# A two-layer graph network with segment maxima on one core: the store of a chunk in seven parts, and another split of the message rows over three engines

**Profile.** One profiled execution on the slowest core, in us unless ns is written; L12 is line 12 of the kernel. 1 busy time (PEld: TensorE's weight loads), 2 busy tenths in 40 slices (PEclk: granted clock), 3 DMA queues, 4 the chain that ended last, 5 costly groups with the idle time before them and its releaser, 6 DMA issues. The chain is left out here.

```text
span 7215.2 us, 159841 instructions
## 1 busy us (share of the span) xinstructions
PE 4286.0 (59%) x13988; PEld 2786.3 (39%) x13988; DVE 5533.9 (77%) x50892; ACT 6060.2 (84%) x59868; POOL 5386.0 (75%) x5705
## 2 busy tenths in 40 slices
PE   5666656666656665665665555556565555555554
PEld 4444444444444443444453333333333333333333
DVE  6888888888888888888547777777777777777773
ACT  5989998888888888888259899889889999998970
POOL 5777777777777777777677777777777777777776
PEclk9666666666666666666656666666666666666665
DMA  3343333333333433333333333333333343333333
GB/s 112 99 106 103 103 98 106 96 106 101 101 103 98 105 97 105 100 102 104 88 75 98 106 104 98 105 106 99 103 105 103 99 106 104 98 105 106 98 108 101
DMA packets 469372, 732.86 MB, mean 102 GB/s; under 512 B 300624, under 2 KB 313508, under 8 KB 436244
## 3 DMA queue, kind: packets, MB, share of 16 engines
q0 software_dynamic: 180960, 278.32, 18.6%
q1 hardware_dynamic: 277528, 426.43, 18.4%
q10 hardware_dynamic: 9756, 17.95, 0.8%
HBM read 397.01 MB, written 322.05 MB: 100 GB/s over the span
## 5 line engine op out<-in xcount | busy, mean ns | idle before, releaser
L454 POOL DMA_INDIRECT rows<-msg_table,ids x5451 | 5155.4, 946 | 1689.9 <-issue 1671.0
L290 ACT COPY pick_t<-feat_t 96x1 f32 x58976 | 5774.8, 187 | 663.7 <-issue 618.7
L290 DVE COPY pick_t<-feat_t 96x1 f32 x43296 | 3125.9, 141 | 1039.7 <-issue 666.6
L606 PE MATMUL bank<-w_blocks,attr_t 128*128 128x384 f32 (+1 forms) x3500 | 1933.0, 645 | 2739.9 <-DVE run L1039 2021.4
L606 PEld LDWEIGHTS bank<-w_blocks,attr_t 128*128 128x128 f32 (+1 forms) x3500 | 797.4, 258 | 3558.0 <-DVE run L1039 1997.8
L1039 DVE SCALAR_TENSOR_TENSOR run<-run,pen,bank 128x96 f32<-128x96 f32 x6250 | 1893.7, 303 | 307.5 <-PE bank L609 231.6
L609 PE MATMUL bank<-rows,ident 128*128 128x384 f32 (+1 forms) x3008 | 1482.4, 583 | 0.0
L609 PEld LDWEIGHTS bank<-rows,ident 128*128 128x128 f32 x3008 | 756.4, 252 | 618.4 <-issue 396.1
L992 DVE TENSOR_TENSOR hot<-iota_bank,node_p 128x1125 bf16<-128x1125 f32 x375 | 462.5, 1233 | 0.4
L616 PE MATMUL bank<-w_msg,pick_t 96*128 96x96 f32 x1598 | 419.8, 398 | 0.0
L996 DVE TENSOR_TENSOR hot<-iota_bank,node_j 128x900 bf16<-128x900 f32 x375 | 379.9, 1013 | 0.0
(11 more groups left out here) (97 smaller groups left out, 831.1 us busy)
## 6 DMA issues: line engine op xcount, KB each, us to landing
run_rows<-run SPq DMA_DIRECT2D x248, 1200.0 KB
attr<-in_edge_attr SPq DMA_DIRECT2D x250, 400.0 KB
rows<-msg_table,ids POOLq DMA_INDIRECT x5451, 2.5
msg_table<-msg_out ACTq DMA_DIRECT2D x40, 234.4 KB
out<-msg_out ACTq DMA_DIRECT2D x20, 234.4 KB
rows<-in_x SPq DMA_DIRECT2D x20, 210.0 KB
msg_out<-in_x SPq DMA_DIRECT2D x20, 210.0 KB
ids<-in_src SPq DMA_DIRECT2D x250, 12.5 KB
```

The source lines that it names most:

```text
L290: ins = copy(pick_t[:, c, at + n:at + n + 1], feat_bytes[:, bass.ds(address - feat_at, 4)].bitcast(F32))
L454: pool.indirect_dma_start(out=rows[:, c, t * D:(t + 1) * D], out_offset=None, in_=table, in_offset=bass.IndirectOffsetOnAxis(ap=ids[:, c, ...
L606: pe.matmul(to, attr_t[0:n * DE, c, g * P:(g + 1) * P], w_blocks[layer][0:n * DE, 0:n * D], start=True, stop=False)
```

**Starting point.**

| | before |
|---|---|
| time, median of 3 runs | 7220.33 us (7219.34 to 7220.56) |
| profiled execution: its time, its span | 7216.9 us, 7215.2 us |
| TensorE matmul busy | 4286.0 us (59%) |
| VectorE busy | 5533.9 us (77%) |
| ScalarE busy | 6060.2 us (84%) |
| GpSimd busy | 5386.0 us (75%) |
| granted TensorE clock, mean | 0.669 |
| DMA | 469372 packets, 732.86 MB |

**Computes.**

```python
def _egnn_conv(x, src, dst, edge_attr, W_msg, W_edge, W_root, b):
    msg = x[src] @ W_msg + edge_attr @ W_edge
    agg = jax.ops.segment_max(msg, dst, num_segments=x.shape[0])
    agg = jnp.where(jnp.isneginf(agg), 0.0, agg)
    return agg + x @ W_root + b

h = jnp.maximum(_layernorm(x, axis=-1), 0.0)
c1 = leaky_relu(_egnn_conv(h, src, dst, edge_attr, W1_msg, W1_edge, W1_root, b1))
c2 = leaky_relu(_egnn_conv(c1, src, dst, edge_attr, W2_msg, W2_edge, W2_root, b2))
return x + c2
```

**Change tried.** The store of a chunk's running maxima becomes seven stores, one a quad, each issued once its columns are made; the special split of the last chunk's store goes. POOL_COLUMNS, the pattern of gathered columns by chunk, becomes 22, 22, 22, 22, 21 in layer 1 (it was 22 throughout) and 21, 22, 21 in layer 2 (it was 22, 21); the last two chunks of a layer keep 25. A chunk with 22 gathered columns leaves 384 picks, one with 21 leaves 512. VectorE makes 160 of them in layer 1 (it was 144) and 224 in layer 2 (it was 208), ScalarE the rest: 240 a chunk before in layer 1, 224 or 352 after (249.6 on average); 176 or 304 before in layer 2 (240), 160 or 288 after (245.3).

```diff
-POOL_COLUMNS = [[22], [22, 21]]
-DVE_ROWS = [144, 208]
+POOL_COLUMNS = [[22, 22, 22, 22, 21], [21, 22, 21]]
+DVE_ROWS = [160, 224]
...
-            def edge_store(ph, k, first=0, last=T):
-                c = k % RING
-                sp.wait_ge(ph.columns, T * k + last)
-                sp.dma_start(run_chunks[:, k, first * D:last * D], run[:, c, first * D:last * D]
-                             ).then_inc(ph.stored[c], 16)
+            def edge_store(ph, k):
+
+                for t, n in QUADS:
+                    sp.wait_ge(ph.columns, T * k + t + n)
+                    sp.dma_start(run_chunks[:, k, t * D:(t + n) * D], run[:, k % RING, t * D:(t + n) * D]
+                                 ).then_inc(ph.stored[k % RING], 16)
...
-                for k in range(CHUNKS - RING, LAST):
+                for k in range(CHUNKS - RING, CHUNKS):
                     edge_store(ph, k)
-
-                edge_store(ph, LAST, 0, TAIL)
-                edge_store(ph, LAST, TAIL, T)
...
-                    pool.wait_ge(ph.stored[c], 16 * (len(range(c, CHUNKS, RING)) + (c == LAST % RING)))
+                    pool.wait_ge(ph.stored[c], 16 * NQ * len(range(c, CHUNKS, RING)))
...
-                    wait_slot(dve, ph.stored[c], 16 * (k // RING))
+                    wait_slot(dve, ph.stored[c], 16 * NQ * (k // RING))
```

More of the change, by code:

```diff
@@ L73 @@
 NQ = len(QUADS)
-TAIL = T - 5
 HOT_PARTS = [(0, 9), (9, 17), (17, 25)]
```

**Outcome.** Slower: a run takes 2.2% more time than it did.

The changed kernel takes 7382.92 us (7380.24 to 7384.85) against 7220.44 us: the ratio is 1.0225, with a 95% interval of 1.0207 to 1.0243. It is slower by 162 us; the forecast was 54 us faster.

A forecast was written before the change was run, and what follows sets the result against it. GpSimd's gathers were taken as the limit: 45 removed x 1.256 = 56 us, nearly all arriving as VectorE and ScalarE stay just under its new period, so 7220 - 54 = 7166 us, range 7150 to 7245.

The forecast's parts named there:

- GpSimd set the period before: Whole kernel: GpSimd issues gathers without a pause, 1.256 us each, so a chunk with 22 gathers lasts about 27.6 us.
- the 21 gathers saved there: Layer 2: 21 of the 45 gathers removed, each 1.256 us, if GpSimd stays the limit.
- the balance of VectorE in layer 2: VectorE has no room in layer 2, but 1.4 us saved covers 1.2 us of picks, leaving it just under GpSimd's new period.
- The cost of the picks: VectorE's 16 more picks a chunk cost about 1.2 us, as two batches of 0.57 us.
- The saving: VectorE at a chunk's store: at least half of the loss goes with seven parts, 1.4 us.
- the gaps come from the store's traffic: While a whole chunk's store drains, ScalarE loses about 1.9 us and VectorE shows gaps of 1.09 and 1.62 us.
- ScalarE, which the parts were to save 1 us a chunk: ScalarE at a chunk's store: at least half of its loss of about 1.9 us goes, 1 us.
- 24 gathers, 30 us, saved there: Layer 1: 24 gathers removed at 1.256 us each, one chunk in five having 21 instead of 22.
- where the prediction had 9.6: Layer 1: ScalarE takes 9.6 more picks a chunk on average, costing it 0.9 us a chunk.
- The other side as the prediction named it: Stalls stay whatever a store's size; ScalarE sets the period, 0.9 and 0.5 us a chunk later: about 7370 us; slower 0.17.

**Why the prediction was wrong.**

**The main cause.** VectorE was level with GpSimd in layer 2, and the change gave it 16 more picks a chunk. They cost 1.78 us a chunk (with the new split alone a chunk of layer 2 takes 28.69 us, before 26.91 us), and storing in parts gave only 0.31 us of that back (28.38 us with both). Layer 2 grew from 3335.7 to 3490.2 us, 154.5 us of the 167.9 us by which the profiled span grew. With those 16 picks left out, and all else of the change in, the kernel took 7225.99 us against 7229.74 us for the kernel before on the same chip (ratio 0.9994). With the seven stores alone it took 7228.37 us (0.9999): the stores by themselves cost no measurable time.

**What held: GpSimd set the period before.** The prediction took GpSimd, with 1.25 us a gather and no pause, as the limit. The seven stores alone left VectorE 66.6 us of waiting in 2400 us of layer 2, where it had 1.0 us, and the time did not move. Where GpSimd is the limit again, with the 16 picks left out, layer 2 takes 3316.2 us, 26.7 us less than with the seven stores and the old split; the forecast for the 21 gathers saved there was 21 x 1.256 = 26 us.

**The step that failed: the balance of VectorE in layer 2.** The prediction said that VectorE had no room there, then set 1.2 us for 16 picks against 1.4 us of estimated saving, and so left it just under GpSimd. Both terms were mis-sized, both the wrong way. The columns of layer 2 show by how much. The table has the mean time in us from the running maximum of one column to that of the next, over 115 chunks (5 to 119, the columns of a chunk counted from 0); a star marks columns with two batches of picks. With the seven stores alone, the 1.56 us at column 24 hold a wait for TensorE.

| columns | before | new split alone | seven stores alone | whole change | whole change, little stored |
|---|---|---|---|---|---|
| 0 | 4.01* | 4.01* | 2.08* | 2.08* | 2.16* |
| 4, 12, 20 | 1.01 | 1.01 | 1.26 | 1.27 | 1.02 |
| 8, 16 | 1.01 | 1.91* | 1.24 | 2.16* | 1.91* |
| 24 | 0.96 | 0.96 | 1.56 | 1.21 | 0.96 |
| the other 18 | 0.94 | 0.94 | 0.94 | 0.94 | 0.94 |

- The cost of the picks was taken as two batches of copies at 0.57 us. A second batch in a column adds 0.90 us (1.01 to 1.91 us in columns 8 and 16), and two of them are the 1.8 us a chunk. The 0.57 us leave out the load of the batch's eight addresses, 0.59 us on VectorE's sequencer, of which only a part runs beside the copies of the batch ahead.
- The saving was a guess, half of the gaps seen at the store. In column 0, where the whole store had drained, the parts took 1.93 us away, more than the 1.4 us that were forecast. But the prediction put nothing for the six other stores of a chunk: each first column of a later quad became longer by about 0.25 us (4, 8, 12, 16, 20 and 24), 1.5 us together. What was left is 0.3 to 0.4 us.

Together that is +1.47 us a chunk, where the forecast was -0.2 us. Over the 122 chunks in which VectorE makes picks layer 2 grew by 177 us (26.92 to 28.37 us a chunk); the last three chunks, without picks, took 29.1 us in place of 51.1 us, which leaves the 154.5 us.

**Right in kind, wrong in remedy: the gaps come from the store's traffic.** The prediction read the gaps of VectorE and ScalarE while a store drains as an effect of it, and that is so: when layer 2 stored 48 KB in place of 1200 KB a chunk, ScalarE's issue gaps in 2400 us fell from 172.4 to 79.2 us and VectorE's from 362.3 to 272.0 us, and layer 2 fell to 3316.8 us although VectorE made all its picks. The trace also shows what stretches: the loads of the addresses. While the store of a chunk drains in the kernel before, at the two gaps of 1.09 and 1.62 us that the prediction read (5022 to 5024 us), VectorE's loads took 1339 and 1912 ns:

```profile
L282 DVEq TENSOR_LOAD <-picks x2: 1339/1626/1912, 5022.1 to 5023.7; - x2
```

against a median of 593 ns in 4200 to 6600 us, the same before, with the whole change and with little stored, where only the longest differ (2008, 1921 and 1119 ns):

```profile
L282 DVEq TENSOR_LOAD <-picks x2319: 591/593/2008, 4199.8 to 6598.9; - x194
```

```profile
L281 DVEq TENSOR_LOAD <-picks x2367: 591/593/1921, 4199.7 to 6599.5; - x198
```

```profile
L281 DVEq TENSOR_LOAD <-picks x2497: 591/593/1119, 4199.7 to 6599.6; - x193
```

What VectorE's loads of a chunk took beyond 0.593 us each comes to 2.0 us before, 1.7 us with the whole change and 0.2 us with little stored. That is where the remedy failed: in place of two long loads a chunk (over 0.7 us, 1.53 us on average) there are nearly six shorter ones (0.88 us). For ScalarE, which the parts were to save 1 us a chunk, the issue gaps fell from 2.42 to 2.16 us a chunk beside the old split and from 2.77 to 2.04 us beside the new one.

**Layer 1.** The prediction had 24 gathers, 30 us, saved there; the layer took 13.1 us more. In 600 to 3000 us GpSimd begins to wait (24.4 us), TensorE now waits 76.6 us for ScalarE's picks, and ScalarE and VectorE have next to no wait left:

```profile
L613 PE MATMUL bank<-w_msg,pick_t 96*128 96x96 f32 x560 | 167.1, 430 | 76.6 <-ACT pick_t L289 76.6
```

So the saved gathers were spent on the engines that took over their picks. Both have a part: the chain of work that ended last runs over VectorE up to about 2400 us and over ScalarE's picks from there to the end of the layer (81.5% of 2500 to 3500 us). With the split alone ScalarE's picks are 72% of that chain in layer 1, which took 3429.7 us; with the stores alone it took 3400.5 us. The change gave VectorE 16 picks more a chunk there and ScalarE 9.0 (1104 in 123 chunks), where the prediction had 9.6. No run gave one of the two its old share in layer 1, so what each costs there stays open.

**The other side as the prediction named it.** It gave 7370 us for stalls that stay as they are, which is near the measured time, but with ScalarE as the new limit at 0.9 and 0.5 us a chunk. In layer 2, where nearly all of the time was lost, ScalarE waited for TensorE (99.4 us in 2400 us) and VectorE did not: the number was close by luck, the engine was another. Only in the last third of layer 1 does the chain run over ScalarE.

Why a load of addresses takes longer while a store drains isn't shown. Another source of such gaps is the supply of instructions. The Trainium skill says ("Runtime: NRT & Kernel Launch", section "Instruction fetch mechanics") that an engine's sequencer fetches its next instructions through a DMA queue of its own while it works on the current ones, and that crossing from one block of them to the next costs one step of that queue, mostly hidden. The trace of the kernel before agrees in that it leaves little for it: of VectorE's 373.2 us of issue gaps in 4200 to 6600 us, 351 us end within 0.12 us of the end of an address load, and of ScalarE's 215.7 us 213 us.

**What to carry to other kernels.**

Where three engines are level, take the next load off one of them only after the engine that receives it has been shown to have room, by its waits in that very stage; "it waits for nobody" is the sign that it has none. Price the receiver's load by the whole interval from one step to the next in the trace (here 0.90 us for a second batch), not by the busy time of the instructions added (0.57 us). Cutting a transfer up can move a stall that its traffic causes to as many places as there are parts: here one of 1.93 us became six of about 0.25 us. So count the new stalls as well, test the part that is meant to make room alone, and read the new waits of the engine that it frees.

**What the runs showed of the hardware.**

- A store of 1200 KB a chunk as seven DMAs (six of 192 KB, one of 48 KB), 685,096 packets in all in place of 469,372, made no measurable difference in time (ratio 0.9999).
- Loading eight addresses from SBUF into registers took VectorE's sequencer 0.593 us (the median), 1.3 and 1.9 us while a store of 1200 KB drained. It does not count as busy time, and as a rule the eight copies of 96x1 behind it (0.57 us) could not start before it had ended.
- Cutting layer 2's store to 48 KB a chunk, with GpSimd, VectorE and ScalarE doing all their work, took ScalarE's issue gaps from 172.4 to 79.2 us in 2400 us and VectorE's from 362.3 to 272.0 us: a DMA that no engine is seen to wait for still slowed two engines that copy within SBUF.
